# A six-stage transformer block on one core: a stage loads and normalises the next stage's first chunk and some of its weights, the order of the sequences is turned round, and the first heads' loads are spread

## The edit

One `Norm` (tiles, semaphores and identity) now serves all stages, through a `StageNorm` per stage. `conv_attention`, the first `routed_experts` and `project_context` each load and normalise the first chunk of the stage behind them. The first `routed_experts` also loads and splits Wq, Wv and Wk, and `project_context` the weights of the second `routed_experts`; the first `routed_experts` still loads its own weights at its start, now ahead of its constants and of its second chunk. `project_qkv` and the attention behind it take the first sequence first, each sequence's chunks still from its end. In the attention, the loads that stood together at the first group are spread: the ones for its first units at unit 0, queries and keys of quarter 2 at unit 5, the next group's high parts at unit 10, quarter 3 at unit 14. The core of the diff:

```diff
+    def load(self, engine, view, i, row, loaded):
+        wait_for(engine, self.xn_ready, i)
+        engine.dma_start(self.x[:], view[bass.ds(row, CHUNK), :].rearrange("(t p) d -> p t d", p=P)).then_inc(
+            loaded, 16
...
+class StageNorm:
+    def __init__(self, norm, stage, loads_before, row_of=lambda i: i * CHUNK, following=None, by_pool=False):
+        self.norm, self.before, self.row_of, self.following = norm, stage * CHUNKS, row_of, following
+        self.loads_before, self.by_pool = loads_before, by_pool
+        self.xn, self.identity = norm.xn, norm.identity
+        self.set_constants, self.start_first, self.finish_first = norm.set_constants, norm.start_first, norm.finish_first
+    def load(self, engine, view, i):
+        loaded = self.norm.x_loaded_by_pool if self.by_pool else self.norm.x_loaded
+        self.norm.load(engine, view, i + self.before, self.row_of(i), loaded)
+    def load_following(self, engine):
+        view, row = self.following
+        self.norm.load(engine, view, CHUNKS + self.before, row, self.norm.x_loaded)
+    def take_moments(self, dve, i, constants):
+        n = (i + self.before) + 1
+        if self.by_pool:
+            dve.wait_ge(self.norm.x_loaded_by_pool, n * 16 - 16 * (self.before + 1))
+        else:
+            dve.wait_ge(self.norm.x_loaded, n * 16 - 16 * (self.before - self.loads_before))
+        self.norm.take_moments(dve, i + self.before, constants)
+    def apply(self, pool, i):
+        self.norm.apply(pool, i + self.before)
+    def wait(self, engine, i):
+        engine.wait_ge(self.norm.xn_ready, i + (self.before + 1))
+    def more(self, i):
+        return not isinstance(i, int) or i + 2 < CHUNKS + (self.following is not None)
...
-                if norms_more(i):
+                if isinstance(i, int) and i + 2 == CHUNKS:
+                    norm.load_following(sp)
+                elif norm.more(i):
...
-            norm.load(sp, x_in, 0)
+            if not prepared:
+                for n in range(3):
+                    experts.weights.load(sp, n)
             for dst, src in experts.constants:
                 sp.dma_start(dst, src).then_inc(experts.constants_loaded, 16)
-            for n in range(3):
-                experts.weights.load(sp, n)
             for i in range(1, 3):
                 norm.load(sp, x_in, i)
...
+                elif i + 3 == CHUNKS and norm.following is not None:
+                    norm.load_following(sp)
+                if projection is not None and isinstance(i, int) and 0 < i < CHUNKS:
+                    projection.load(sp, i - (CHUNKS - 3))
...
-            norm.set_constants(pool)
-            norm.start_first(pool)
...
-            pe.wait_ge(experts.constants_loaded, experts.constants_due)
-            pe.wait_ge(norm.xn_ready, 1)
+            norm.wait(pe, 0)
             turn_x()
...
+                if projection is not None and isinstance(i, int) and i > 0:
+                    projection.weights.write_high(act, i - (CHUNKS - 3))
+            all_steps(act, step, peeled=3)
...
+class Projection:
+    def __init__(self, nc, ctx, w):
+        def sbuf(name, shape, dt=fp32):
+            return ctx.enter_context(nc.sbuf_tensor(f"{name}_p", shape, dt))
+        def sem(name):
+            return ctx.enter_context(nc.semaphore(f"{name}_p"))
+        self.wq, self.wk, self.wv = (Split(sbuf, n, [P, KT, D]) for n in ("Wq", "Wk", "Wv"))
+        self.staged = [sbuf(f"staged{e}", [P, KT, D]) for e in range(2)]
+        self.weights = Weights(sem, [
+            (split, w[n].rearrange("(k p) n -> p k n", p=P), self.staged[e][:])
+            for split, n, e in ((self.wq, "Wq", 0), (self.wv, "Wv", 1), (self.wk, "Wk", 0))
+        ], "p")
+    def load(self, sp, n):
+        if n == 2:
+            sp.wait_ge(self.weights.ready, 1)
+        self.weights.load(sp, n)
...
+                    row, token = b * D, c * -CHUNK + (CHUNKS_PER_SEQUENCE - 1) * CHUNK
+                    first = token + b * T
...
-            def load_others():
-                load_values(0)
-                load_later(0, 0)
-                for c in range(1, QC):
-                    load_queries(0, c)
-                    load_keys(0, c)
+            def load_beside_first(u):
+                if u == 0:
+                    load_values(0)
+                    load_later(0, 0)
+                    load_queries(0, 1)
+                    load_keys(0, 1)
+                    return
+                due = {5: 2, 10: 0, 14: 3}
+                if u not in due:
+                    return
+                sp.wait_ge(bank_filled, exponentials_done(0, FIRST, u - 1))
+                if due[u]:
+                    load_queries(0, due[u])
+                    load_keys(0, due[u])
+                    return
                 for c in range(QC):
...
-            load_others()
             for g in range(QUADS):
                 for u in range(UNITS):
                     if g > 0 and u < TAIL + 1:
                         at(g - 1, UNITS + u)
+                    if g == 0:
+                        load_beside_first(u)
...
+                if i < 3:
+                    experts.weights.load(sp, i)
+                if i == 3:
+                    norm.load_following(sp)
...
+            norm.apply(pool, CHUNKS)
...
+                if isinstance(i, int) and i >= CHUNKS - 2:
+                    for n in range(3)[:1] if not last else range(1, 3):
+                        experts.weights.write_high(act, n)
...
+                    if t == 1 and isinstance(i, int) and i >= CHUNKS - 2:
+                        for n in range(1) if not last else range(1, 3):
+                            experts.weights.write_low(dve, n)
+                if isinstance(i, int) and i == CHUNKS - 2:
+                    norm.take_moments(dve, CHUNKS, (bank_drained, KT))
...
+    def first_of_sequence(i):
+        return (QC - 1 - i) * CHUNK if isinstance(i, int) and i < QC else i * -CHUNK + (CHUNKS + QC - 1) * CHUNK
+    with ExitStack() as all_stages:
+        norm = Norm(nc, all_stages, "n")
+        conv_attention(nc, StageNorm(norm, 0, 0, following=(x1, 0)), x, x1, w)
         with ExitStack() as held:
             maxima = Maxima(nc, held)
-            project_qkv(nc, x2, qT, kT, v, later, w, maxima)
+            with ExitStack() as until_projected:
+                projection = Projection(nc, until_projected, w)
+                with ExitStack() as used:
+                    experts = Experts(nc, all_stages, used, w, "e1", None)
+                    routed_experts(
+                        nc, StageNorm(norm, 1, CHUNKS, following=(x2, first_of_sequence(0))), experts, x1, x2, "e1", False, projection
+                    )
+                project_qkv(nc, StageNorm(norm, 2, 2 * CHUNKS, first_of_sequence, by_pool=True), projection, x2, qT, kT, v, later, w, maxima)
             causal_product_attention(nc, qT, kT, v, later, context, w, maxima)
-        project_context(nc, context, x2, x3, w)
-        routed_experts(nc, sems, x3, out, "e2", w, experts)
+        with ExitStack() as used:
+            again = Experts(nc, all_stages, used, w, "e2", experts)
+            project_context(nc, StageNorm(norm, 2, CHUNKS + 1, following=(x3, 0)), again, context, x2, x3, w)
+            routed_experts(nc, StageNorm(norm, 3, 2 * CHUNKS + 1), again, x3, out, "e2", True)
```

More of the change, by code:

```diff
@@ L124, in __init__ @@
         self.constants_set = sem("constants_set")
[L126 to L131, removed]
-        )
-    def take_moments(self, dve, i):
-        dve.wait_ge(self.x_loaded, 16 * (i + 1))
+        self.identity = sbuf("identity", [P, P])
+    def load(self, engine, view, i, row, loaded):
+        wait_for(engine, self.xn_ready, i)
+        engine.dma_start(self.x[:], view[bass.ds(row, CHUNK), :].rearrange("(t p) d -> p t d", p=P)).then_inc(
+            loaded, 16
+        )
+    def take_moments(self, dve, i, constants):
         wait_for(dve, self.xn_ready, i)
@@ L410, in step @@
                         ).then_inc(residual_ready, 1)
-                if norms_more(i):
+                if norm.more(i):
                     pool.wait_ge(bank_filled, Counts(i, last).filled(("x", KT - 1)))
@@ L528, in step @@
                 if not last:
-                    pe.wait_ge(norm.xn_ready, i + 2)
+                    norm.wait(pe, i + 1)
                     for k in range(KT):
@@ L752, in step @@
                 contexts_low(0)
-                if norms_more(i):
-                    norm.take_moments(dve, i + 2)
+                if norm.more(i):
+                    norm.take_moments(dve, i + 2, (norm.norm.constants_set, 2))
                 mask_scores(2)
@@ L805, in __init__, with routed_experts @@
         ], "w", None if earlier is None else earlier.weights)
-def routed_experts(nc, sems, x_in, x_out, tag, w, earlier=None):
+def routed_experts(nc, norm, experts, x_in, x_out, tag, prepared, projection=None):
     with ExitStack() as ctx:
@@ L933, in turn_logits @@
```

(70 more changed lines are left out.)

57 lines of the change are left out of this document (19 added, 38 removed).

## The computation

```python
x = x + attn_a(layernorm(x))   # causal conv of 3 taps to q, k, v of 128, 8 heads of 64, blocks of 128 tokens, then a 128 -> 512 projection
x = x + ffn(layernorm(x))      # router over 8 experts of rank 64, only the best expert's output counts, times its probability
x = x + attn_b(layernorm(x))   # 16 heads of 32, 512 -> 512 projections Wq, Wk, Wv, Wo
x = x + ffn(layernorm(x))      # the same experts again

# attn_b: a masked score is 0, not minus infinity, so later tokens still count
scores = einsum('bthd,bshd->bhts', q, k) * tril
attn = softmax(scores / T ** 0.5)
out = einsum('bhts,bshd->bthd', attn, v).reshape(B, T, 512) @ Wo
```

## Baseline

| | |
|---|---|
| median of 3 runs | 2738.09 us (2735.09 to 2742.4) |
| the profiled execution | 2737.83 us |
| its span in the profile | 2736.2 us |
| TensorE busy | 2503.7 us (92%) |
| VectorE / ScalarE / GpSimd busy | 53% / 42% / 27% |
| mean granted TensorE clock | 0.954 |
| mean DMA rate | 98 GB/s |

### Profiler output for the unedited kernel

The page is one execution under the profiler, slowest core; times in us unless marked ns, Lnnn a source line. Parts: engine busy times, 40 slices in busy tenths (PEclk is TensorE's granted clock), DMA queues, the critical chain, the costliest instruction groups (busy, mean ns, idle before and its releaser), DMA issues. The chain is left out here.

```text
span 2736.2 us, 42327 instructions
## 1 busy us (share of the span) xinstructions
PE 2503.7 (92%) x15264; PEld 1473.7 (54%) x15264; DVE 1453.2 (53%) x1770; ACT 1144.7 (42%) x2653; POOL 730.1 (27%) x580
## 2 busy tenths in 40 slices
PE   6999998599969999679999999999999999796999
PEld 4777776478758877323333333333333333474877
DVE  4555554476543365346665656565566650234664
ACT  3444454211123433245555655555555556211121
POOL 1334332132134533311313122221213131101321
PEclk9999999799989999779999999999999999897999
DMA  4111110233245543642424242423324220463332
GB/s 121 47 47 46 55 68 31 91 111 122 77 157 200 199 170 140 179 125 56 97 70 90 71 94 67 93 65 82 85 59 89 47 55 9 143 215 124 114 116 77
DMA packets 180908, 267.11 MB, mean 98 GB/s; under 512 B 11408, under 2 KB 67472, under 8 KB 180752
## 3 DMA queue, kind: packets, MB, share of 16 engines
q1 hardware_dynamic: 178576, 256.62, 31.7%
q0 software_dynamic: 2176, 8.39, 0.9%
HBM read 172.43 MB, written 92.27 MB: 97 GB/s over the span
## 5 line engine op out<-in xcount | busy, mean ns | idle before, releaser
L2195 ACT ACTIVATE exps_b<-banks_b 128x512 f32<-128x512 f32 (+3 forms) x1280 | 616.5, 532 | 476.1 <-PE banks_b L2068 465.9
L1222 DVE TENSOR_REDUCE piece_peaks_m<-banks_b 128x4 f32<-128x2048 f32 x179 | 410.5, 2293 | 356.1 <-PE banks_b L1210 356.1
L2068 PE MATMUL banks_b<-queries_b,keys_b 97*128 97x512 f32 (+3 forms) x1280 | 461.6, 433 | 41.1 <-issue 25.4
L2068 PEld LDWEIGHTS banks_b<-queries_b,keys_b 97*128 97x128 f32 x1280 | 204.3, 193 | 492.2 <-ACT exps_b L2195 415.3
L1966 POOL TENSOR_TENSOR exps_b<-exps_b,since_b 128x512 f32<-128x512 f32 x128 | 163.5, 1278 | 602.3 <-ACT exps_b L2195 602.3
L2087 PE MATMUL banks_b<-exps_b,values_b 128*32 128x512 f32 (+3 forms) x2560 | 308.3, 554 | 0.4 <-POOL exps_b L1966 0.2
L2098 PE MATMUL banks_b<-exps_b,ones_b 128*32 128x512 f32 (+3 forms) x2560 | 304.8, 549 | 0.0
L1008 ACT ACTIVATE xT_high_e<-banks_e 128x512 fp32r<-128x512 f32 x64 | 34.4, 602 | 282.9 <-PE banks_e L202 282.9
L401 POOL TENSOR_TENSOR probs_a<-probs_a,over_sums_a 128x512 f32<-128x512 f32 x64 | 65.9, 1040 | 283.5 <-DVE over_sums_a L729 283.5
L628 ACT ACTIVATE probs_a<-masked_a,minus_peak_a 128x128 f32<-128x128 f32 x256 | 99.0, 394 | 42.2 <-DVE minus_peak_a L724 42.2
L1087 DVE TENSOR_TENSOR hidden_e<-banks_e,gate_e 128x512 f32<-128x512 f32 x64 | 43.8, 689 | 111.7 <-PE banks_e L59 111.7
(11 more groups left out here) (279 smaller groups left out, 4760.6 us busy)
## 6 DMA issues: line engine op xcount, KB each, us to landing
queries_b<-qT SPq DMA_DIRECT2D x96, 256.0 KB, 5.5
keys_b<-kT SPq DMA_DIRECT2D x96, 256.0 KB, 5.2
x_e<-x SPq DMA_DIRECT2D x16, 1024.0 KB, 6.0
result_e<-x SPq DMA_DIRECT2D x16, 1024.0 KB, 5.5
x_a<-x SPq DMA_DIRECT2D x8, 1024.0 KB, 7.7
result_a<-x SPq DMA_DIRECT2D x8, 1024.0 KB, 5.4
x<-result_a SPq DMA_DIRECT2D x8, 1024.0 KB, 4.3
x<-result_e SPq DMA_DIRECT2D x8, 1024.0 KB, 7.5
```

The lines of the kernel that those rows point to most:

```text
L1222: dve.tensor_reduce(peaks[:, :, a, 3 + k], four, AX.X, ALU.max).then_inc(self.entry_taken, 1)
L2068: pe.matmul(out[:, 0 : CHUNK - q0], keys[0 : ROWS + 1, j // TT, h, tile(j % TT)], queries[0 : ROWS + 1, c, h, q0:], start=True, stop=True, ...
L2195: act.activation(exps[u % KEPT][:, h, 0:width], bank[:, 0:width], ACT.Exp, scale=B_SCALE).then_inc(bank_drained, 1)
```

## A guess before measuring

TensorE is busy 92% of the span, so gains lie in the gaps between blocks, four of them touched: 10 + 12 + 16 + 18 - 4 = 52 us, giving 2686 us, with a range of 2668 to 2706 us.

## Timing with the edit

New time over old: 0.9833, so faster.

The changed kernel takes 2688.51 us (median of 4 runs, 2686.42 to 2690.22) where the kernel before took 2736.59 us in the same comparison: 48.1 us less, a ratio of 0.9833 with a 95% interval of 0.982 to 0.9846. The profiled execution's span is 2686.7 us, 49.5 us under that of before.

What follows compares the result with a forecast made beforehand.

Steps and rivals of the forecast that it cites:

- The expert stages: Starts of the two expert stages: the wait for the first normalised chunk shrinks, saving 10 us at the first, 12 at the second.
- The projection: Projection's start: with chunk and weights ready only the turn and its split remain, some 5 to 6 us; 16 us go.
- The attention's start: Attention's start: with loads spread, the second peak row lands before the units need it; all 18 us go.
- The costs: 3 MB more loads in the output projection and weight splits on VectorE in two stages' last steps: 4 us lost.
- The loads in the output projection: Extra loads hold back its chunks; with late spread loads in the attention, over 60 us new waits, 2750 us; slower: chance 0.03.
- The order of the sequences: Order in which the sequences are taken: claimed to cost nothing.

## Afterwards

### Why the prediction came out right, and which of its terms did not

The main cause of the measured 48.1 us is TensorE's idle time at the starts of four stages, as predicted: 61.9 us went there, read from the store times of the two traces. A stage's first step runs here from the last store of the stage before to its own first store. The largest single part is the attention's start, 20.8 us. There TensorE had waited 17.9 us for the second peak row, the 8 KB of negated score peaks (`minus_peaks_T_b`) that its next units need. The spread of its first loads, put alone into the kernel before, made it 20 us faster (ratio 0.9926, interval 0.991 to 0.9943); taken back alone from the changed kernel it cost 15 us, and that wait was there again with 17.2 us.

- **The expert stages, predicted 10 and 12 us** for a first chunk that is ready at the block's start, less at the first stage because it still loads its own weights. Measured 9.2 and 12.0 us in their first steps. At the first one these weights became the next bound, as predicted: TensorE turned the chunk at 508.86 us, and the low part of the down weights was written from 516.95 us. With the chunk's load and norm alone back in the second stage its first step grew by 17.1 us, about 5 us of which are the longer norm of that experiment. The handover to the first stage was not taken back alone.
- **The projection, predicted 16 us** for a ready chunk and ready weights. Measured 19.9 us. The first product moved from 22.7 to 5.2 us behind the block's start, 17.5 us; the rest is the clock. The windows below are from the kernel before and then from the changed kernel; the first row is over the first 6 us of the projection's products. The columns are the window, its length, the busy us of PE, PEld, DVE, ACT and POOL with their instructions, then the granted clock, the DMA share and GB/s:

```profile
785.10:791.00 5.90, 5.70 (x14) 4.58 (x15) 5.90 (x6) 1.55 (x2) 0.00 (x0) 0.53 0.01 3
1178.80:1191.00 12.20, 12.16 (x59) 4.50 (x63) 5.20 (x3) 6.88 (x15) 1.25 (x2) 0.50 0.40 107
```

```profile
768.00:774.00 6.00, 5.68 (x25) 4.62 (x26) 3.65 (x10) 0.60 (x1) 0.88 (x2) 1.00 0.17 66
1142.30:1154.50 12.20, 11.16 (x86) 4.67 (x83) 6.88 (x3) 8.58 (x19) 2.87 (x6) 0.99 0.53 127
```

  The granted clock was 0.53 there, the lower level of 1.2 GHz, after TensorE had waited for the split of Wq; in the changed kernel it was 1.00. The second row of each fence shows the same for the attention behind its second peak row, 0.50 against 0.99. The prediction counted waits and left out the slow stretch that follows a wait. With the weights alone loaded in the projection again its first step grew by 11.5 us, so the chunk without the weights brings only 8.4 of the 19.9 us.
- **The attention's start, predicted 18 us** for a second peak row that lands before its units need it. Measured 20.8 us: the wait of 17.9 us and some of the same slow stretch. The row did land in time: it was issued as soon as it was ready, at 1132.44 us, and landed 6.2 us later, before its unit at 1142.29 us; before, it stood 17.5 us behind the other issues and then took 8.8 us to land. What the clock adds is not fixed: the kernel before had a first step of 86.2 us and 14.6 us of products at 0.50 behind the wait, the changed kernel with its loads put back together 81.8 us and 5 us of them.
- **The costs, predicted 4 us.** This is the term that was mis-sized. The prediction counted 3 MB of loads and some splits. The output projection took 6.0 us more, and the two expert stages 6.4 and 4.3 us after their starts, 16.7 us in all. The largest cost was not counted: in a line of the diff that its core above leaves out, the turn of the logits in the expert stages became a plain product, two matmuls in place of one transpose for each tile, 0.64 us in a middle step. With three of four tiles transposed again, the kernel took 2676.31 us at a ratio of 0.9785 (0.9759 to 0.981; the changed kernel's is 0.9833, 0.982 to 0.9846), a step fell from 28.85 to 28.38 us, and the two stages lost 9.1 us. In the first expert stage, loading and splitting the projection's weights made one step longer by about 1.7 us and the last by 0.7 us: with them taken out, the steps were 28.90 and 25.08 us instead of 30.64 and 25.78.
- **The loads in the output projection** were named, with late loads in the attention, as the way to a slower kernel, by over 60 us of new waits. They did hold its chunks back, but the stage grew by 6 us only. With the second expert stage loading its own weights, the output projection took 128.8 instead of 133.6 us and the expert stage's start 3.8 us more; the time, 2685.45 us at a ratio of 0.9816 (0.9781 to 0.985), is not to be told from the changed kernel. Preparing those weights gains nothing that these runs can tell.
- **The order of the sequences, predicted to cost nothing.** The attention's start became as short with the old order (64.5 us with the spread alone) as with the new (65.4 us). The new order wasn't tried alone. The handover at the projection needs it: with the old order the projection starts with the chunk that the expert stage stores last.
- **What remains** of the difference between the two traces is +3.3 us in the conv attention and -7.1 us in the attention behind its first step. The first is not the change's as far as the runs tell: the last step of the conv attention took 48.9 to 49.9 us in six other kernels, five of which have the changed code there, and 51.9 us in the changed kernel's own trace. The second is open. The attention behind its first four stores took 1002.6 to 1013.5 us over eight traces, and the two with the old order of the sequences are the longest (1012.7 us in the kernel before, 1013.5 us with the spread alone, against 1002.6 to 1011.7 us with the new order, 1006.0 us of them in the changed kernel). One trace each can't tell a gain of the order from scatter.

So the mechanism was right, and that the total came so near is in part luck: the gains at the starts were 6 us larger than predicted and the costs about 13 us larger, and some 4 us that the runs don't explain went the changed kernel's way in the traces.

### What to carry to other kernels

Read a stage's start for the chain of what becomes ready last: handing over the chunk pays only until the weights are next in line, and the reverse, so price each half with the other one in place. A wait of TensorE can cost more than its length: behind the waits at the projection and the attention the products ran at 0.50 to 0.53 of the clock, which the row of the wait doesn't show. In the diff, price the small instructions that stand in every step of a loop as well as the large ones at its edges: here a replaced transpose cost 0.64 us in a middle step, and three quarters of it turned back gave the two expert stages 9.1 us.

### What the runs showed of the hardware that was not expected

- A transpose of a 16x128 float32 tile was one record of 208 ns; the same turn as a product with the identity was two, of 258 ns each, and four tiles of it cost a middle step 0.64 us.
- A small transfer can wait for the large ones issued before it. At the attention's start before the change, the first and third peak rows of 8 KB, issued at 1142.54 and 1184.57 us, took 1.9 and 1.8 us from issue to landing; the second, issued at 1169.89 us right behind 27 loads, took 8.8 us. The Trainium skill, in "DMA: Bandwidth & Descriptors", section "Two DMAs through the same engine are not ordered", says that within one queue of one DMA engine descriptors start in order; the trace fits that, with 8.8 us against 1.9 us. The DMA engines were also 91% busy then (1160 to 1180 us), and no run separates the two.
- The granted clock of TensorE varies between runs of the same code: the same low stretch in the last step of the conv attention (from about 459.5 us) lasted 17.1 us in the changed kernel's trace and 10.2 us in three others that have the same code there, and that step took 51.9 us where theirs took 48.9 to 49.1 us.
